# Rotary halves in paired tiles, joined by small transfers, in a local-attention stage

## The reference, cut to the stage that changes

Four attention blocks and three expert blocks come first. The last stage is a two-layer transformer with local attention; the change lies in how its q and k are made.

## Time and profile before

| What | Value |
|---|---|
| Time, median of 3 runs | 678.38 us (676.12 to 695.71) |
| The profiled execution's own time | 676.59 us |
| Span of its slowest core | 673.7 us |
| TensorE busy | 550.8 us (82%) |
| VectorE busy | 420.0 us (62%) |
| ScalarE busy | 375.2 us (56%) |
| GpSimd busy | 169.2 us (25%) |
| First projection of layer 1, of layer 2 | at 533.57, at 601.00 us |
| First scores of layer 1, of layer 2 | at 558.14, at 625.57 us |

### The profile page before, as it was taken

How to read it: one execution, slowest core, us unless ns; L and a number is a source line. 1 busy time by engine, 2 the same in 40 slices (tenths; PEclk the granted TensorE clock), 3 DMA queues, 4 the chain that set the end, 5 groups by cost and what they waited for, 6 DMA issues and landing times. The chain is left out here.

```text
span 673.7 us, 9466 instructions; the slowest of 8 cores (664.3 to 673.7 us)
## 1 busy us (share of the span) xinstructions
PE 550.8 (82%) x3456; PEld 231.8 (34%) x3464; DVE 420.0 (62%) x698; ACT 375.2 (56%) x639; POOL 169.2 (25%) x166
## 2 busy tenths in 40 slices
PE   4766665837786988899999998899999898889875
PEld 2201110315332433343444433112222445654554
DVE  4998899863345765444444447868990566446642
ACT  2999999942341545322622222357887576257634
POOL 3986784600111110000000001100110174116410
PEclk9799996977897979999999999859999999899999
DMA  8400006335655000000291002200000020002000
GB/s 249 156 1 1 0 1 167 84 110 141 202 186 145 2 1 1 0 1 0 90 335 54 1 1 88 76 0 1 1 1 1 0 63 1 2 0 63 2 1 16
DMA packets 12574, 37.90 MB, mean 56 GB/s; under 512 B 1456, under 2 KB 7856, under 8 KB 12016
## 3 DMA queue, kind: packets, MB, share of 16 engines
q1 hardware_dynamic: 11120, 33.11, 15.9%
q10 hardware_dynamic: 640, 2.10, 1.4%
q0 software_dynamic: 768, 2.10, 1.3%
HBM read 27.60 MB, written 7.60 MB: 52 GB/s over the span
## 5 line engine op out<-in xcount | busy, mean ns | idle before, releaser
L1390 POOL TENSOR_TENSOR a_dmg<-a_d_pad 128x1856 f32<-128x1856 f32 (+3 forms) x24 | 91.5, 3837 | 33.5 <-PE PS L1490 23.4
L1120 ACT ACTIVATE a_probs<-PS 128x512 f32<-128x512 f32 x128 | 66.9, 605 | 32.8 <-PE PS L1018 32.2
L1679 DVE SCALAR_TENSOR_TENSOR a_bond<-a_a_pad,a_pos,PS 128x464 f32<-128x464 f32 (+3 forms) x128 | 83.1, 719 | 0.2
L1180 DVE TENSOR_REDUCE a_mx<-PS 128x2 f32<-128x1024 f32 x64 | 74.4, 1219 | 8.9 <-PE PS L1007 8.8
L452 ACT ACTIVATE m_silu<-PS 128x512 f32<-128x512 f32 x43 | 25.5, 597 | 65.8 <-PE PS L391 65.8
L536 DVE TENSOR_TENSOR m_prod<-m_silu,PS 128x512 f32<-128x512 f32 x43 | 29.6, 688 | 51.0 <-ACT m_silu L452 35.4
L1577 ACT ACTIVATE a_dmg<-a_dmg,w_a 128x1856 f32<-128x1856 f32 (+3 forms) x32 | 61.1, 1910 | 0.2 <-DVE a_dmg L1692 0.2
L1570 ACT ACTIVATE a_bond<-a_bond 128x1856 f32<-128x1856 f32 (+3 forms) x32 | 58.3, 1821 | 2.7 <-DVE a_bond L1679 2.7
L1490 PE MATMUL PS<-a_dmg,w_a_later 128*32 128x464 f32 (+3 forms) x256 | 36.9, 651 | 20.2 <-ACT a_dmg L1577 20.2
L1490 PE MATMUL PS<-a_bond,w_a_later 128*32 128x464 f32 (+3 forms) x256 | 36.8, 649 | 19.3 <-ACT a_bond L1570 19.1
L391 PE MATMUL PS<-X,w_m 128*128 128x512 f32 x86 | 45.4, 610 | 1.7 <-ACT m_silu L452 1.7
(11 more groups left out here) (348 smaller groups left out, 964.0 us busy)
## 6 DMA issues: line engine op xcount, KB each, us to landing
w_f<-f_f_dram SPq DMA_DIRECT2D x1, 5453.0 KB, 25.3
w_m<-m_f_dram SPq DMA_DIRECT2D x1, 4640.0 KB, 19.9
scratch<-a_probs SPq DMA_DIRECT2D x8, 512.0 KB, 4.1
w_m<-m_f_dram SPq DMA_DIRECT2D x1, 2692.5 KB, 17.5
a_band<-scratch SPq DMA_DIRECT2D x8, 256.0 KB, 8.7
a_band<-scratch ACTq DMA_DIRECT2D x8, 256.0 KB, 6.7
f_v_even<-f_v POOLq DMA_DIRECT2D x16, 128.0 KB, 2.2
a_q_str<-strip_scratch SPq DMA_DIRECT2D x2, 768.0 KB, 5.8
```

The source lines that it names most:

```text
L1120: act.activation(probs[:, step % RING, j, :], PS[:, 4 + v % 3, :], ACT.Exp).then_inc(exped, 1)
L1180: dve.tensor_reduce(mx[:, g % 2, tt, 2 * pr:2 * pr + 2], PS[:, bank:bank + 2, :], AX, ALU.max, negate=True).then_inc(maxed, 1)
L1390: pool.tensor_tensor(dmg[:, n % RING, :, t0:], later, own, ALU.subtract).then_inc(dmg_in, 1)
L1679: m = dve.scalar_tensor_tensor(bond[:, n % RING, c, t0:], a_pad[:, g, d + t0:d + T], pos[:, d:d + 1], PS[:, OWN_A, t0:], ALU.add, ALU.subt ...
```

```diff
-    LAYERS, HALVES, TILES = 2, 2 * TT, 8
+    LAYERS, HALVES, PAIRS = 2, 2 * TT, 4
...
-    SCORES_AT = TILES
+    SCORES_AT = PAIRS
...
+            for u in range(LAYERS):
+                for m in range(PAIRS):
+                    sp.wait_ge(qk_ready, at(u, PAIRS, m + 1))
+                    for part in range(2):
+                        for j in range(4):
+                            low = 64 * (j % 2) + 32 * part
+                            tile = 2 * (m // 2) + j // 2
+                            to = k[low:low + 32, tile, 64:64 + T] if m % 2 else q[low:low + 32, tile, :]
+                            sp.dma_start(to, staged[32 * j:32 * j + 32, m, part, :]).then_inc(moved[m], 16)
...
-                pe.matmul(PS[:, qk_bank(m), :], W[f"qk{u}"][:, bass.ts(ORDER[m], P)], h[:, :],
-                          start=True, stop=True).then_inc(projected, 1)
+                g = u * PAIRS + m
                 if m >= 2:
-                    pe.wait_ge(crossed_ready, g - 1)
-                pe.matmul(PS[:, swap_bank(m), :], W[f"qk_sw{u}"][:, bass.ts(ORDER[m], P)], h[:, :],
-                          start=True, stop=True).then_inc(swapped, 1)
+                    pe.wait_ge(crossed_ready, 2 * (g - 1))
+                    pe.wait_ge(sq_ready, 2 * (g - 1))
+                for part in range(2):
+                    pe.matmul(PS[:, pair_bank(m) + part, :], W[f"qk{u}"][:, bass.ts(2 * m + part, P)], h[:, :],
+                              start=True, stop=True).then_inc(projected, 1)
...
+                for part in range(2):
+                    pe.wait_ge(sq_ready, 2 * g + part + 1)
+                    mm = pe.matmul(PS[:, sums_bank(m), :], W["head_ones"], sq[:, m % 2, part, :],
+                                   start=(part == 0), stop=(part == 1))
+                mm.then_inc(summed, 1)
...
             def scores(u, n):
...
                 if n == 1:
-                    pe.wait_ge(log_ready, at(u, TILES, TILES))
-                if tt == 0 and side == 1:
-                    pe.wait_ge(qk_ready, at(u, TILES, TILES))
+                    pe.wait_ge(crossed_ready, 2 * at(u, PAIRS, PAIRS))
+                    pe.wait_ge(log_ready, at(u, PAIRS, PAIRS))
+                if tt == 0:
+                    pe.wait_ge(moved[2 * side], 128 * (u + 1))
+                    pe.wait_ge(moved[2 * side + 1], 128 * (u + 1))
...
                     if 0 <= n < HALVES:
                         scores(u, n)
+                    if tick == PAIRS:
+                        norm_sums(u, PAIRS - 1)
...
                 for tick in range(TICKS):
-                    if tick < TILES:
+                    if 0 <= tick - 1 < PAIRS:
+                        invert_norm(u, tick - 1)
+                    if tick < PAIRS:
                         square(u, tick)
...
+                dve.scalar_tensor_tensor(straight[:, g % 3, part, :], src, own, W["cos"][:, bass.ts(kind, T)],
+                                         ALU.mult, ALU.mult).then_inc(straight_ready, 1)
+                dve.scalar_tensor_tensor(crossed[:, g % 3, 1 - part, :], src, other, W["sin"][:, bass.ts(kind, T)],
+                                         ALU.mult, ALU.mult).then_inc(crossed_ready, 1)
...
-                dve.scalar_tensor_tensor(to, rnorm[:, m % 2, :], 1e12, straight[:, g % 3, :], ALU.min, ALU.mult)\
+                own = rnorm[:, m % 2, :].rearrange("p (o t) -> p o t", o=1).to_broadcast([P, 2, T])
+                dve.scalar_tensor_tensor(staged[:, m, :, :], own, 1e12, straight[:, g % 3, :, :], ALU.min, ALU.mult)\
                    .then_inc(qk_ready, 1)
...
                 for tick in range(TICKS):
-                    if tick < TILES:
-                        keep_straight(u, tick)
-                        cross(u, tick)
-                    if 0 <= tick - NORM_LAG < TILES:
+                    if NORM_LAG <= tick < PAIRS:
                         normalise(u, tick - NORM_LAG)
+                    if tick < PAIRS:
+                        rotate(u, tick, 0)
+                        rotate(u, tick, 1)
                     n = tick - SCORES_AT
                     if 0 <= n < HALVES:
                         maxima(u, n)
+                    if PAIRS <= tick < PAIRS + NORM_LAG:
+                        normalise(u, tick - NORM_LAG)
```

More of the change, by code:

```diff
@@ L1822, in local_ffn @@
     HEAD_ROWS = (slice(0, 64), slice(64, P))
-    ORDER = (0, 4, 1, 5, 2, 6, 3, 7)
-    V_AT = {1: (0,), 2: (1,), 3: (2,), 4: (3,)}
     NORM_LAG = 2
-    SCORES_AT = TILES
+    SCORES_AT = PAIRS
     TURN_LAG, PV_LAG = 2, 3
@@ L1836, in local_ffn @@
         v_even = s.sb(f"{tag}_v_even", [P, TT, T])
-        straight = s.sb(f"{tag}_straight", [P, 3, T])
-        crossed = s.sb(f"{tag}_crossed", [P, 3, T])
-        sq = s.sb(f"{tag}_sq", [P, 2, T])
+        straight = s.sb(f"{tag}_straight", [P, 3, 2, T])
+        crossed = s.sb(f"{tag}_crossed", [P, 3, 2, T])
+        staged = s.sb(f"{tag}_staged", [P, PAIRS, 2, T])
+        sq = s.sb(f"{tag}_sq", [P, 2, 2, T])
         rnorm = s.sb(f"{tag}_rnorm", [P, 2, T])
-        scale = s.sb(f"{tag}_scale", [P, LAYERS, 4])
+        scale = s.sb(f"{tag}_scale", [P, LAYERS, 3, 2])
         neg_max = s.sb(f"{tag}_neg_max", [P, RING, 4])
@@ L1862, in local_ffn @@
         projected = s.sem(f"{tag}_projected")
-        swapped = s.sem(f"{tag}_swapped")
         sq_ready = s.sem(f"{tag}_sq_ready")
@@ L1871, in local_ffn @@
         qk_ready = s.sem(f"{tag}_qk_ready")
+        moved = [s.sem(f"{tag}_moved{m}") for m in range(PAIRS)]
         v_made = s.sem(f"{tag}_v_made")
@@ L1912, in half, with pair_bank, sums_bank @@
             return n % TT, n // TT
[L1914 to L1920, removed]
+        V_BANK = 6
+        def pair_bank(m):
+            return 0 if m % 2 == 0 else 4
+        def sums_bank(m):
+            return 3 if m % 2 == 0 else 7
         def place(p, use):
@@ L1959, in _ @@
                 for tick in range(TICKS):
-                    if tick < TILES:
[L1961 to L1968, removed]
+                    if tick < PAIRS:
+                        g = u * PAIRS + tick
+                        pool.wait_ge(straight_ready, 2 * (g + 1))
+                        pool.wait_ge(crossed_ready, 2 * (g + 1))
+                        pool.tensor_tensor(straight[:, g % 3, :, :], straight[:, g % 3, :, :], crossed[:, g % 3, :, :],
+                                           ALU.add).then_inc(rotated, 1)
+                    if tick < TT:
+                        shift_v(u, tick)
                     n = tick - SCORES_AT
@@ L1984, in project @@
                     pe.wait_ge(lower_ready, u + 1)
-                g = u * TILES + m
-                if m >= 3:
-                    pe.wait_ge(log_ready, g - 2)
-                pe.matmul(PS[:, qk_bank(m), :], W[f"qk{u}"][:, bass.ts(ORDER[m], P)], h[:, :],
-                          start=True, stop=True).then_inc(projected, 1)
-                if m >= 2:
-                    pe.wait_ge(crossed_ready, g - 1)
-                pe.matmul(PS[:, swap_bank(m), :], W[f"qk_sw{u}"][:, bass.ts(ORDER[m], P)], h[:, :],
-                          start=True, stop=True).then_inc(swapped, 1)
-            def norm_sums(u, m):
-                pe.wait_ge(sq_ready, at(u, TILES, m + 1))
-                pe.matmul(PS[:, qk_bank(m), :], W["head_ones"], sq[:, m % 2, :], start=True, stop=True)\
-                  .then_inc(summed, 1)
+                g = u * PAIRS + m
+                if m >= 2:
+                    pe.wait_ge(crossed_ready, 2 * (g - 1))
[3 more added lines that the diff above has]
+                              start=True, stop=True).then_inc(projected, 1)
+            def norm_sums(u, m):
+                g = u * PAIRS + m
+                if m >= 2:
+                    pe.wait_ge(log_ready, g - 1)
+                for part in range(2):
[3 more added lines that the diff above has]
+                mm.then_inc(summed, 1)
             def make_v(u, tt):
-                if tt >= 2:
-                    pe.wait_ge(v_ready, at(u, TT, tt - 1))
-                pe.matmul(PS[:, 6 + tt % 2, :], h[:, bass.ts(tt, P)], W[f"v{u}"], start=True, stop=True)\
+                if tt:
+                    pe.wait_ge(v_ready, at(u, TT, tt))
+                pe.matmul(PS[:, V_BANK, :], h[:, bass.ts(tt, P)], W[f"v{u}"], start=True, stop=True)\
                   .then_inc(v_made, 1)
@@ L2009, in scores @@
                 if n == 0:
-                    pe.wait_ge(qk_ready, at(u, TILES, 4))
-                    pe.wait_ge(crossed_ready, at(u, TILES, TILES))
+                    pe.wait_ge(crossed_ready, 2 * at(u, PAIRS, PAIRS - 1))
+                    pe.wait_ge(sq_ready, 2 * at(u, PAIRS, PAIRS - 1))
                 if n == 1:
-                    pe.wait_ge(log_ready, at(u, TILES, TILES))
-                if tt == 0 and side == 1:
-                    pe.wait_ge(qk_ready, at(u, TILES, TILES))
+                    pe.wait_ge(crossed_ready, 2 * at(u, PAIRS, PAIRS))
[3 more added lines that the diff above has]
```

(75 more changed lines are left out.)

## The result

The kernel with the change took 686.75 us (median of 4 runs, 683.22 to 690.42) against 677.25 us for the kernel before in the same comparison: 1.0175 times as long, with a 95% interval of 1.0121 to 1.0228. The forecast was 668 us in a range of 660 to 677 us, so the time moved the other way. Some executions run slower throughout, at a lower granted clock on the cores of one die: the ratios and their intervals here leave those out, while the medians count all, so a ratio is not the quotient of the two medians beside it. The profiled execution took 683.22 us.

A forecast was written before the change was run, and what follows sets the result against it. TensorE was taken to set the pace, VectorE nearly level after the change, first scores waiting for the join: 6.5 us earlier, less 1 and 0.5 us, leaves 5 us a layer; 678.4 - 10 = 668 us, range 660 to 677 us.

The forecast's parts named there:

- TensorE's part: Projection of queries and keys, each last-stage layer: dropping 8 of 28 passes at 0.88 us saves 7.0 us, leaving about 17.6 us.
- The second pair's normalisation: VectorE, each last-stage layer: second pair normalised about 13 us after the start, each double-width normalisation taking about 1.2 us.
- The join: Transfers joining the second pair's halves before first scores: 4.1 us landing plus perhaps 1 us for eight issues; scores near 18 us.
- The last two pairs: Behind the first scores: 1 us charged for the last pair's late norm sums, 0.5 us for its halves at the fifth score tick.
- The slow side named in the forecast: A pair's eight transfers landing serially at 2.2 us: join 17.6 us, about 693 us; slower by over 2% given 0.07.

## Why the prediction was wrong

The main cause is the issue of the small transfers that bring the rotated halves to their heads. Per layer SyncE issues 32 transfers of 64 KB, each of which holds its queue for 0.62 us (16 of them from 613.26 to 623.18 us), some 20 us in all, and the scores wait for them. With the same bytes in 8 transfers a layer, which leaves out the right placing of the halves and nothing else, the kernel went from 1.0175 to 0.9895 of the time before (0.9843 to 0.9946), and its last stage from 153.0 to 135.2 us (140.1 before the change); with no transfers at all, the scores reading the staging tile itself, the stage took 131.4 us. The loss also needs the order of work that starves this queue: with 32 transfers issued without a gap the kernel took 1.0015 of the time before, neither loss nor gain.

- **TensorE's part.** The forecast was that 8 of 28 passes go and that their 7.0 us a layer are TensorE's to give. That held: with no transfers the first scores start 16.42 us after the first projection in layer 2 and 17.92 us in layer 1, against 24.57 us before. 6.7 to 8.2 us a layer were there to be had, in part because two of the remaining 20 passes, the last pair's norm sums, now stand behind these scores.
- **The second pair's normalisation.** It was forecast 13 us after the first projection and came at 14.6 us in layer 2 and 16.1 us in layer 1. The first pair's normalisation was sized at 1.2 us, which is what it takes alone (1.22 us), but took 3.28 and 4.00 us beside GpSimd's addition of 2.37 us, and ended 1.09 us behind it both times. That the addition held it up is read from this timing; no run takes the addition away. In layer 1 VectorE also began rotating 1.3 us later, behind the stage's set-up. This step was short by 1.6 to 3.1 us a layer.
- **The join.** This is the failing step, and the first to fail. The prediction sized the moving of a pair's halves by one 512 KB store that landed after 4.1 us and let "eight issues add perhaps a microsecond". Eight issues took 4.9 us, and the second pair's queued behind the first pair's: 8.4 us from normalisation to scores where some 5 were charged. With two issues of 256 KB a pair it was 3.1 us. So the first scores start 23.0 to 24.5 us after the first projection, and not near 18 us; the 6.5 us of gain became 0.1 to 1.5 us.
- **The last two pairs.** This step failed as badly. The forecast charged 1 us for the late norm sums and 0.5 us for the last transfers. Measured, the way from the first to the fifth scores grew by 7.9 us in layer 1 and 7.4 us in layer 2. Without transfers it grew by 4.0 us, so 3.4 to 3.9 us are the transfers'. The norm sums of the last pair stand behind the first scores, the last two normalisations behind the first maxima, so SyncE stands idle for 5.8 us (layer 2) and then issues for another 10 us. With only the norm sums put ahead of the first scores the stage shortened by 3.1 us on the slowest core and less on the others, because the fifth scores then waited for the transfers all the longer (3.31 us in layer 2). With the two normalisations also ahead of the maxima the queue ran without that gap, the stage took 138.5 us, and the kernel 1.0015 of the time before (0.996 to 1.007).
- **The slow side named in the forecast** was transfers landing one after another, at 2.2 us each. That would have given some 693 us. The queue was indeed the limit, but by the issue: transfers land 2.0 us after theirs while the next ones are being issued, so each costs the queue 0.62 us and not 2.2.
- **TensorE's clock.** The forecast put it at nothing. Without transfers, the way from the first to the fifth scores of layer 1 took 12.84 us on the slowest core, at a mean granted clock of 0.79 of 2.4 GHz, and 10.83 to 10.85 us on three cores that stayed at 2.4 GHz; before the change it took 8.86 us, at 2.4 GHz too. So of the 4.0 us that are left when the transfers are gone, some 2 us belong to the clock and 2 us to the order of work behind the first scores, which no run takes apart further.

The Trainium skill says under "DMA: Bandwidth & Descriptors", Rules for kernel authors, that many small transfers should be coalesced into one large one, as under 64 KB one pays mostly overhead. The transfers here lie at the edge of that figure, and the trace points the same way: at 64 KB a transfer the 512 KB of a pair hold the queue for 4.9 us, at 256 KB for 1.11 us.

## What to carry to other kernels

Price a batch of small transfers by what each issue holds its queue (here 0.62 us for 64 KB), times their number, and ask in front of what the last one stands; the landing time of a single transfer says little. When passes are removed from the busiest engine, the gain is only there if the data that the next step needs come as early as that engine does. And when a slow queue stands between two engines, feed it ahead of everything that waits for its output.

## What the runs showed of the hardware

- An issue on SyncE's queue took 0.57 us (the median) and 0.62 us from one to the next for 32 partitions of 2 KB each; for 128 partitions of 2 KB two issues took 1.11 us. Between 64 and 256 KB, size hardly mattered.
- In the kernel with the change, a VectorE operation of 128x1024 that reads two tiles in SBUF took 1.22 us alone (at 627.77 us) and 3.28 to 4.00 us beside a GpSimd addition of 2.37 us: in layer 2 it started at 609.95 us, the addition ran from 609.77 to 612.14, and the operation ended at 613.23, 1.09 us behind it. Where VectorE began first (615.79 against 616.02 us), it kept its 1.21 us and the addition took 3.20 us. Rotations, which read one operand from PSUM, kept their 0.74 us beside another such addition (606.38 to 608.75 us). The Trainium skill, "SBUF — State Buffer", SBUF: two separate sides, describes this: a VectorE operation with two SBUF inputs and a GpSimd operation that reads SBUF share a port pair, which whichever starts first holds for its whole instruction while the other blocks. The trace agrees for layer 2. In layer 1 the VectorE operation began at 536.59 us, ahead of the addition at 537.14 us, and still ended 1.09 us behind it (540.59 against 539.50), while GpSimd was issuing a transfer when it began; there the measurement differs from the page's rule that the first to start goes first, and why stays open.

```profile
536.59 4.00 DVE L2295 SCALAR_TENSOR_TENSOR f_staged<-f_rnorm,f_straight 128x1024 f32<-128x1024 f32 x1 [0.50 <-ACT f_rnorm L2194]
...
537.14 2.36 POOL L1974 TENSOR_TENSOR f_straight<-f_straight,f_crossed 128x1024 f32<-128x1024 f32 x1
...
616.02 3.20 POOL L1974 TENSOR_TENSOR f_straight<-f_straight,f_crossed 128x1024 f32<-128x1024 f32 x1 [2.92 <-DVE f_crossed L2285]
```

- Behind an idle time of 6.5 us TensorE's granted clock fell to 1.2 GHz (from the first to the fifth scores it was 0.65 of 2.4 GHz on average in layer 1, 0.77 in layer 2): the norm sums of one pair, 1.98 us at 2.4 GHz, took 3.12 us in layer 2 and 3.61 us in layer 1. With passes whose results nobody reads until 1.28 us ahead of the scores, in layer 2, it was at 2.4 GHz (first mask 0.41 us); with such passes until 2.31 us ahead of them, in layer 1, it was not (0.64 us). The length of the idle time alone does not decide: with the norm sums put ahead of the first scores TensorE was idle for 3.48 us in either layer, and the first mask behind it took 0.41 us in layer 1 and 0.64 us in layer 2.
